# Unread products in four more waits of TensorE, in the second cross attention's front and in the tail of a two-layer decoder

### What does this kernel compute?

```python
xn = layer_norm(x, g_norm)
q = l2norm(split_heads(xn @ Wq)) * q_scale        # 16 heads of 64
k = l2norm(split_heads(ctx @ Wk, null key first)) * k_scale
attn = softmax(q @ k.T * 8)                       # 77 keys and a null key
x = _layernorm(x + layer_norm((attn @ v) @ Wout, g_out))
...
cluster_scores = xf @ cluster_sigs.T
tile_scores = xf @ sigs.T
h = gelu(xf @ compress_w1 + compress_b1)
comp = tanh(h @ compress_w2 + compress_b2)
# one of 64 tiles per token by the scores; its row of the table scales a direction
x = _layernorm(layer_norm(xf + mag * directions[tile_idx] * output_scale[0]))
```

### What was edited?

Four calls of `keep_going` are added: 2 products before the wait for `n_c` of half 0, 2 before the wait for `n_c` of half 1, 2 between the two parts of the first tile's weight turning (`between` runs before the second part), and 5 in the tail between half 0 and half 1. Nothing reads what they write, and nothing else changes.

```diff
             def first_scores_pe(pe):
                 pe.wait_ge(y_tc, 4)
+                keep_going(pe, 5, 2)
                 pe.wait_ge(n_c, 1)
                 a1.scores(pe, 0, 0)
...
                 queries_pe(pe, 1)
                 pe.wait_ge(q_c, YC)
+                keep_going(pe, 7, 2)
                 pe.wait_ge(n_c, 2)
                 a1.scores(pe, 1, 0)
                 a1.scores(pe, 1, 1)
-                a1.tiles_pe(pe)
+                a1.tiles_pe(pe, between=lambda: keep_going(pe, 7, 2))
...
             def spline_pe(pe):
                 spline_in_pe(pe, 0)
+                keep_going(pe, 6, 5)
                 spline_in_pe(pe, 1)
```

### Where does the old version spend its time?

One profiled execution on the slowest core, in us unless ns is written; L12 is line 12 of the kernel. 1 busy time (PEld: TensorE's weight loads), 2 busy tenths in 40 slices (PEclk: granted clock), 3 DMA queues, 4 the chain that ended last, 5 costly groups with the idle time before them and its releaser, 6 DMA issues.

```text
span 456.3 us, 6662 instructions; the slowest of 8 cores (450.6 to 456.3 us)
## 1 busy us (share of the span) xinstructions
PE 393.8 (86%) x2185; PEld 299.2 (66%) x2185; DVE 305.6 (67%) x831; ACT 216.4 (47%) x595; POOL 69.9 (15%) x88
## 2 busy tenths in 40 slices
PE   7997998869888999998999988999999887994930
PEld 3555556769877438877785565888888776883410
DVE  1697894887887958777587896484205335586757
ACT  1586227766635252567873661222224548851200
POOL 8960114332007610001011000000000000001000
PEclk9998999999999998999899999999999897997685
DMA  7810000000005034792000532000000000000001
GB/s 188 236 70 1 1 0 1 1 1 3 0 1 184 1 89 101 110 290 88 2 0 1 184 115 72 1 0 1 1 0 1 0 2 0 0 3 0 0 1 46
DMA packets 22723, 20.51 MB, mean 45 GB/s; under 512 B 10395, under 2 KB 21176, under 8 KB 22176
## 3 DMA queue, kind: packets, MB, share of 16 engines
q1 hardware_dynamic: 22528, 20.04, 15.4%
q0 software_dynamic: 160, 0.04, 0.2%
HBM read 19.51 MB, written 0.56 MB: 44 GB/s over the span
## 4 chain that ended last, share of the span: by engine, by line
PE 45%; DVE 11%; ACT 7%; issue 2%; ACTq 0%; DVEq 0%
PE PS L2249 6%; PE PS L2256 6%; PE PS L1740 6%; PE PS L1720 3%; ACT sc L1750 3%; PE PS L2337 2%; PE PS L2213 2%; PE PS L2713 2%; PE PS L2738 2%; PE PS L1490 1%; PE PS L2329 1%; DVE sc L1786 1%; PE PS L315 1%; PE PS L1446 1%; PE PS L1451 1%
## 5 line engine op out<-in xcount | busy, mean ns | idle before, releaser
L2249 PE MATMUL PS<-bias,bk 128*128 128x256 f32 x128 | 32.8, 381 | 1.5 <-ACT bias L321 1.5
L2256 PE MATMUL PS<-bv,xvw 128*128 128x256 f32 x128 | 32.5, 379 | 0.0
L2290 ACT ACTIVATE xvw<-PS 128x256 f32<-128x256 f32 x32 | 12.3, 383 | 40.8 <-PE PS L2249 40.8
L2615 POOL TENSOR_TENSOR resid<-xa,bet 128x512 f32<-128x512 f32 x2 | 2.5, 1268 | 170.2 <-DVE xa L273 170.2
L1750 ACT ACTIVATE sc<-PS,minus_max,rq 128x78 f32<-128x78 f32 x64 | 25.7, 430 | 5.4 <-DVE minus_max L1779 5.3
L2249 PEld LDWEIGHTS PS<-bias,bk 128*128 128x128 f32 x128 | 24.0, 190 | 5.1 <-ACT bias L321 2.0
L2256 PEld LDWEIGHTS PS<-bv,xvw 128*128 128x128 f32 x128 | 24.3, 190 | 3.4
L1740 PE MATMUL PS<-xvw,pT 128*128 128x256 f32 x80 | 20.4, 410 | 1.3 <-ACT pT L1758 1.3
L1740 PE MATMUL PS<-O,pT 128*128 128x256 f32 x80 | 19.8, 401 | 0.2 <-ACT pT L1758 0.2
L1740 PEld LDWEIGHTS PS<-xvw,pT 128*128 128x128 f32 x80 | 15.9, 205 | 4.5 <-DVE gram L1906 1.4
L1181 DVE SCALAR_TENSOR_TENSOR branch<-ywq,midw,branch 128x512 f32<-128x512 f32 x24 | 18.3, 762 | 0.3
(11 more groups left out here) (503 smaller groups left out, 1008.8 us busy)
## 6 DMA issues: line engine op xcount, KB each, us to landing
bk<-in_L_xattn_Wkv SPq DMA_DIRECT2D x1, 2048.0 KB
bv<-in_L_attn_k SPq DMA_DIRECT2D x1, 2048.0 KB, 16.2
bk<-in_L_attn_kT SPq DMA_DIRECT2D x1, 2048.0 KB, 8.4
bv<-in_L_attn_v SPq DMA_DIRECT2D x1, 2048.0 KB, 10.0
bias<-biasrow SPq DMA_DIRECT2D x8, 154.0 KB, 6.5
ywq<-in_L_ffn_w1T SPq DMA_DIRECT2D x1, 1024.0 KB, 6.6
ywo<-in_L_ffn_w2T SPq DMA_DIRECT2D x1, 1024.0 KB, 9.0
ywq<-in_L_xattn_Wq SPq DMA_DIRECT2D x1, 1024.0 KB, 17.1
```

The costliest lines, as they stand in the source:

```text
L2249: m = pe.matmul(PS[:, 4 + k % 2, 0:W], bk[:, c, n * P:(n + 1) * P], xsT[:, c, half * W:(half + 1) * W], start=c == 0, stop=c == ND - 1)
L2256: m = pe.matmul(PS[:, 6 * half + i, 0:D], gl[:, k % 3, i * P:(i + 1) * P], bv[:, n, :], start=n == 0, stop=n == BC - 1)
L2290: do(act.activation(gl[:, k % 3, :], PS[:, 4 + k % 2, 0:W], ACT.Gelu), b_g)
```

### How fast was the old version?

| what | value |
|---|---|
| time, median of 3 runs | 460.07 us (459.84 to 460.37) |
| profiled execution, its own time | 458.03 us |
| its span on the slowest core (core 1) | 456.3 us |
| spans of the cores 0 to 7 | 450.6, 456.3, 453.1, 456.1, 454.2, 453.6, 453.6, 456.2 us |
| TensorE, VectorE, ScalarE busy | 393.8, 305.6, 216.4 us |
| granted clock of TensorE on core 1, 355 to 360 us | 0.66 |
| 375 to 380 and 380 to 385 us | 0.95 and 0.50 |
| 385 to 390 us | 0.86 |
| 415 to 420, 420 to 430 and 430 to 435 us | 0.71, 0.50 and 0.93 |
| 360 to 375 and 390 to 415 us | 1.00 |

### What was expected?

The bound was a chain of waits alternating between TensorE, its clock falling to 1.2 GHz, and its feeding engines. Terms -0.5 + 1.3 + 1.2 = 2 us, taken as about 1.3, gave 458.8 us, between 456.8 and 461.0.

### Did it help?

About level: a run takes 0.23% less time than it did.

The change makes the kernel slightly faster: 459.04 us against the 459.9 us of before, medians of 20 runs each; the ratio is 0.9977 with a 95% interval of 0.9966 to 0.9988, so about 1.1 us (0.6 to 1.6) are gone.

A forecast was written before the change was run, and what follows sets the result against it.

The forecast's parts named there:

- First place: Ahead of half 0's scores: two products, 1.7 us in a 0.45 us wait, counted as a loss of 0.5 us.
- The sum: Over the four fills: -0.5 + 1.3 + 1.2 = 2 us on the slowest core, its time moving by about 1.3 us.
- Second place: Ahead of half 1's scores: two products in a 0.40 us wait, scores 1.3 us later, claimed nearly free.
- Third place: Between the weight turning's parts: two products in 1.47 us of wait, counted as 1.3 of some 2.8 us gained.
- Tail: Between the tail's halves: five products, 4.3 us, fill a 4.49 us wait; half 1 at full clock gains 1.0 to 1.5.
- The way to the other side: Clock falls before the fills, products take 1.7 us each, both halves' scores start 3 us late: 462 us; slower had chance 0.21.

### Why was the prediction right in its total and wrong in two of its terms?

The kernel takes 0.23% less because the five products between the tail's two halves keep TensorE at full clock through half 1. On core 1, which began the second cross attention's front at nearly the same time in both traces, the way from the tail's second half to the end is shorter by 0.67 us (35.01 to 34.34). The way up to there, from the front's first turns, is even (75.85 us before, 75.76 after): what the products between the two parts of the weight turning gained, those ahead of half 0's scores used up. The runs bear this out. With the products ahead of half 0's scores alone, the longest way up to the tail grew from 75.97 to 76.31 us. With the tail's products alone, the way from there to the end fell from 35.0 to 34.3 us on six of eight cores; the time of that kernel (0.12% less, between 0.36% less and 0.12% more) is not clear by itself. With the products of the weight turning and of the tail, and none ahead of either half's scores, the two ways together came to 107.5 to 108.1 us on all eight cores, against 110.1 with the whole change and up to 111.0 before. The medians differ by 0.86 us and the ratio says 1.06 (0.6 to 1.6); the sum of the two parts on core 1 is 0.76.

Point by point:

- First place, two products ahead of half 0's scores: they were put at a loss of 0.5 us, with the doubt that the clock falls too near to their start to be held up. It is not held up on any of the eight cores, and the term is a loss of 1.3 us: the products run for 3.2 to 3.6 us against a wait of 0.45, the scores behind them run at full clock, and the first exponentials start 1.3 us later. The sum also left out what this does further on: without these two products and all else kept, six of eight cores were 1.3 us shorter up to the tail (the two others 0.4 and 2.0 us longer), seven were 1.2 us shorter in it (33.1 against 34.3), and the time was 0.33% under that of the kernel before (0.08 to 0.59%).
- Second place, two products ahead of half 1's scores: they were called nearly free. In the whole change that is so. They gained nothing either: on cores with no earlier fall, the way up to the tail is 74.4 to 74.5 us with them and without them, when the two products in the weight turning stay. And where the clock has fallen before them, as on four of eight cores with the second and third places alone, they run at half clock, and the way to the tail is 77.7 us (on one of the four 76.2) instead of 74.9. The first place's products make this rarer: with them and the second place's it came on one of the 16 cores of two traces, without them on six of 16. Why was not taken apart further.
- Third place, two products between the parts of the weight turning: they were put at a gain of 1.3 us, with ScalarE as the next limit. This holds: its wait of 1.53 us for TensorE's turns vanished, and the way from the third tile's first exponentials to those of its second half shrank by 1.4 us (6.30 to 4.87 on the same core). On cores where the clock falls earlier it gains nothing: they take 74.9 us up to the tail with these products and without.
- Tail, five products between its halves: they were put at 1.0 to 1.5 us. The mechanism was right (the five products lasted 4.56 us, half 1 ran at full clock, the choice of tiles was made 1.4 us earlier), the size was not: the clock fell about 7 us later than before, at the end of a wait of 1.81 us for ScalarE, so the seven older products ran partly at half clock and outlasted the choice by 0.85 us. Only 0.67 us reached the end on core 1. With one older product less the last stretch was 33.5 us instead of 34.3 on seven of eight cores, which shows that overshoot.
- The sum on the slowest core was put at 2 us and then cut to 1.3, as other cores gain less. They do: up to the end, the five long cores of before gained 0.7 to 0.9 us, two others 0.4, and the shortest lost 1.1. But the sum on core 1 was 0.76 and not 2: the two misses (0.8 at the first place, some 0.5 in the tail) come to 1.3 us, of which the cut of 0.7, made for another reason, covered about half. So the closeness of the total, 458.8 us forecast and 459.04 measured, is in part luck.
- The way to the other side was products at half clock that hold the scores of both halves up by 3 us. At the first place it happened on every core: half 0's scores began 2.4 to 2.8 us late. It cost 1.3 us and not 3, because the clock was full again when they began. At the second place it did not happen in the change.

The Trainium skill, page "TensorE: Matmul & The Clock Gate", section "What's actually happening", says of the clock that "the default state is throttled, and activity releases the throttle". The traces agree in the tail: half 1 ran at 0.50 behind a wait of 4.49 us and at 1.00 behind products of 4.56 us.

### What carries over to other kernels?

Unread products pay where they fit into a wait that is really idle and end no later than it does; count them at half clock too, since a product that was to hold the clock up may itself run after the fall. Put them at the wait after which the work slows down, not at every wait before it: here two products at one place held the clock up as well as four at two places, and two ahead of a wait of 0.45 us on the path made ScalarE's first exponentials 1.3 us late on every core. A product also moves what comes behind it, so look where the next fall lands: with those two left out, the tail was 1.2 us shorter on seven of eight cores. When such a filler makes the work behind it faster, look again at the fillers that stood there already, which may now outlast what they were waiting for.

### What did the runs show of the hardware?

TensorE's granted clock fell while the engine was hardly idle: near 356 us on core 1 of the kernel before, the two waits ahead of the fall were 0.62 and 0.45 us, with 8 instructions on two columns each (1.05 us) between them. Where the fall came differed from core to core in one and the same execution. Of the eight cores of the kernel before, two had the second fall some 6.6 us earlier in the work than five others (30.2 against some 36.8 us behind the front's first turns) and were 0.8 to 1.1 us faster up to the tail. So one and the same filler, two products ahead of half 1's scores, is free on one core and costs 2.8 us on another (77.7 us up to the tail instead of 74.9), and the slowest of eight cores sets the time. With the change, all eight cores came out within 0.08 us of one another from the front's first turns to the end.
